# Target attention in tiles of 32 batches on 4 partitions each, with the mask loaded to 128 partitions

### Which function is being tuned?

```python
scaler = jnp.float32(D) ** 0.5
q = target_key @ W_target.T
k = jnp.einsum('bld,ed->ble', item_keys, W_item)
v = jnp.einsum('bld,ed->ble', item_values, W_value)
scores = jnp.einsum('bd,bld->bl', q, k) / scaler
scores = scores + -100000000.0 * (1.0 - mask.astype(scores.dtype))
w = jax.nn.softmax(scores, axis=1)
return jnp.einsum('bl,bld->bd', w, v)      # B, L, D = 2048, 200, 64
```

### Which lines change?

A tile is now 32 batches, each on 4 partitions with 50 items, and a load brings one tile, in runs of 12800 bytes; a round is still 128 batches and four loads each of keys and values. The mask is loaded in two pieces, round 0 and all other rounds, with one batch of each round on each of 128 partitions (runs of 800 bytes). It is scaled to the bias as it is cast, and moved to the layout of the scores by 16 products of 50 columns; VectorE reads the bias from PSUM. The weighted sums are 50 products of 64 columns for each load instead of 25 of 128, and a spread has 1600 numbers per partition instead of 800. The first targets and two weight matrices are issued by ScalarE.

```diff
-    PARTS = 8
+    PARTS = 4
     TB = P // PARTS
     LI = L // PARTS
-    ROW = LI * D
-    HT, ST, RT = 2, 4, 8
-    HALVES = RT // HT
+    RT, ST, GR = 4, 2, 2
     ROUNDS = B // (TB * RT)
     LEAD = 3
     COLS = 4
-    TM, TD = HT * TB, HT * D
     SQ = 32
     SCALE = float(D) ** -0.5
     MASKED = 100000000.0
 
-    assert COLS * TM == P and TD <= 512 and ROUNDS * RT * TB == B
-    keys_v = keys.rearrange("b (o i) d -> (b o) (i d)", o=PARTS).rearrange(
-        "(c t p) x -> c p t x", p=P, t=HT)
-    values_v = values.rearrange("b (o i) d -> (b o) (i d)", o=PARTS).rearrange(
-        "(c t p) x -> c p t x", p=P, t=HT)
-    RUN_PARTS = 8
-    RUN = RUN_PARTS * LI
-    MP = P // RUN_PARTS
-    mask_v = mask.rearrange("(r t m) (q x) -> r (m q) t x", t=RT, m=TB, x=RUN)
+    assert COLS * TB == P and RT * TB == P and RT * LI <= 512 and ROUNDS * P == B
+    keys_v = keys.rearrange("b (o i) d -> (b o) (i d)", o=PARTS).rearrange("(c p) x -> c p x", p=P)
+    values_v = values.rearrange("b (o i) d -> (b o) (i d)", o=PARTS).rearrange("(c p) x -> c p x", p=P)
+    mask_v = mask.rearrange("(r b) x -> b r x", b=P)
...
-        key_sb = [sb(f"key{j}", [P, HT, LI, D]) for j in range(HALVES)]
-        value_sb = [sb(f"value{j}", [P, HT, LI * D]) for j in range(HALVES)]
-        mask_raw = sb("mask_raw", [MP, RT, RUN], int32)
-        mask_f = sb("mask_f", [MP, RT, RUN])
-        place = sb("place", [MP, RUN_PARTS, P])
-        mask_bias = sb("mask_bias", [P, 2, ST * LI])
-        dots = sb("dots", [P, 2, ST * LI])
-        scores = sb("scores", [P, 2, ST, LI])
-        peak = sb("peak", [P, 2, SQ])
-        peak_t = sb("peak_t", [P, 2, SQ])
-        batch_peak = sb("batch_peak", [P, 2, SQ // PARTS])
-        shift = sb("shift", [P, 2, SQ])
-        weights = sb("weights", [P, 2, ST, LI])
-        weight_sum = sb("weight_sum", [P, 2, ST])
-        spread = sb("spread", [P, HALVES, LI, HT, TB])
+        key_sb = [sb(f"key{j}", [P, LI, D]) for j in range(RT)]
+        value_sb = [sb(f"value{j}", [P, LI * D]) for j in range(RT)]
+        mask_raw = sb("mask_raw", [P, ROUNDS, L], int32)
+        mask_f = sb("mask_f", [P, L])
+        place = sb("place", [P, RT, PARTS, P])
...
+        spread = sb("spread", [P, RT, LI, TB])
...
             load_keys(0, 0, True)
-            sp.dma_start(target_sb[:, 0:HEAD, :], target_head).then_inc(target_in, 16)
-            sp.dma_start(wt_sb[:, :], w_target).then_inc(weights_in, 16)
-            sp.dma_start(wi_sb[:, :], w_item).then_inc(weights_in, 16)
-            load_mask(0, True)
+            sp.dma_start(mask_raw[:, 0, :], mask_v[:, 0, :]).then_inc(mask_in, 16)
             load_keys(0, 1, True)
             sp.dma_start(target_sb[:, HEAD:, :], target_rest).then_inc(target_rest_in, 16)
             sp.dma_start(wv_sb[:, :], w_value).then_inc(wv_in, 16)
-            for j in range(2, LEAD):
-                load_keys(0, j, True)
-            load_mask(1, False)
+            load_keys(0, 2, True)
+            sp.dma_start(mask_raw[:, 1:, :], mask_v[:, 1:, :]).then_inc(mask_rest_in, 16)
...
+            nc.gpsimd.memset(place[:, :, :, :], 0.0).then_inc(place_zero, 1)
             pool.wait_ge(place_zero, 1)
-            nc.gpsimd.affine_select(out=place[:, :, :], in_=place[:, :, :], compare_op=ALU.not_equal, fill=1.0,
-                                    base=0, pattern=[[1, RUN_PARTS], [-1, P]], channel_multiplier=RUN_PARTS).then_inc(place_ready, 1)
+            nc.gpsimd.affine_select(out=place[:, :, :, :], in_=place[:, :, :, :], compare_op=ALU.not_equal,
+                                    fill=1.0, base=0, pattern=[[-PARTS * TB, RT], [1, PARTS], [-1, P]],
+                                    channel_multiplier=PARTS).then_inc(place_ready, 1)
...
-                for k in range(2):
-                    for h in range(HT):
-                        j = HT * k + h
-                        pool.wait_ge(exps_ready, RT * r + ST * k + HT * (h + 1))
+                for j in range(RT):
+                    k, h = j // ST, j % ST
+                    pool.wait_ge(exps_ready, RT * r + j + 1)
+                    if not first:
+                        pool.wait_ge(cross_ready, RT * (r - 1) + j + 1)
+                    nc.gpsimd.tensor_tensor(
+                        spread[:, j, :, :], weights[:, k, h, :].unsqueeze(2).to_broadcast([P, LI, TB]),
+                        own[:, :].unsqueeze(1).to_broadcast([P, LI, TB]), ALU.mult).then_inc(spread_ready, 1)
+                    if h == ST - 1:
                         if not first:
-                            pool.wait_ge(cross_ready, HALVES * (r - 1) + j + 1)
-                        w = weights[:, k, HT * h:HT * (h + 1), :]
+                            pool.wait_ge(denom_ready, r)
                         nc.gpsimd.tensor_tensor(
-                            spread[:, j, :, :, :].rearrange("p i t m -> p t i m"),
-                            w.unsqueeze(3).to_broadcast([P, HT, LI, TB]),
-                            own[:, :].unsqueeze(1).unsqueeze(1).to_broadcast([P, HT, LI, TB]),
-                            ALU.mult).then_inc(spread_ready, 1)
-                    if not first:
-                        pool.wait_ge(denom_ready, r)
-                    nc.gpsimd.tensor_tensor(
-                        sum_spread[:, ST * k:ST * (k + 1), :],
-                        weight_sum[:, k, :].unsqueeze(2).to_broadcast([P, ST, TB]),
-                        own[:, :].unsqueeze(1).to_broadcast([P, ST, TB]),
-                        ALU.mult).then_inc(sums_spread, 1)
+                            sum_spread[:, ST * k:ST * (k + 1), :],
+                            weight_sum[:, k, :].unsqueeze(2).to_broadcast([P, ST, TB]),
+                            own[:, :].unsqueeze(1).to_broadcast([P, ST, TB]),
+                            ALU.mult).then_inc(sums_spread, 1)
...
+            nc.vector.memset(recip[:, :], 1.0).then_inc(out_copied, 1)
...
+                        q = query[k][:, h * D:(h + 1) * D]
+                        nc.vector.tensor_tensor(key_sb[j][:, :, :], key_sb[j][:, :, :],
+                                                q.unsqueeze(1).to_broadcast([P, LI, D]),
                                                 ALU.mult).then_inc(multiplied, 1)
...
+                    if k == 0:
+                        dve.wait_ge(mask_placed, r + 1)
+                    elif not first:
                         invert(r - 1)
                     if not first:
                         dve.wait_ge(exps_ready, RT * (r - 1) + ST * (k + 1))
                     nc.vector.scalar_tensor_tensor(
                         out=scores[:, k, :, :].rearrange("p t i -> p (t i)"), in0=dots[:, k, :], scalar=SCALE,
-                        in1=mask_bias[:, k, :], op0=ALU.mult, op1=ALU.add).then_inc(masked, 1)
+                        in1=mask_ps[:, k * ST * LI:(k + 1) * ST * LI], op0=ALU.mult,
+                        op1=ALU.add).then_inc(masked, 1)
...
+            act.dma_start(target_sb[:, 0:HEAD, :], target_head).then_inc(target_in, 16)
+            act.dma_start(wt_sb[:, :], w_target).then_inc(weights_in, 16)
+            act.dma_start(wi_sb[:, :], w_item).then_inc(weights_in, 16)
...
-            def cast_mask(r, first):
-                act.wait_ge(mask_in, 16 * (r + 1))
+            def cast_mask(r, raw, first):
                 if not first:
                     act.wait_ge(mask_placed, r)
-                nc.scalar.copy(mask_f[:, :, :], mask_raw[:, :, :]).then_inc(mask_cast, 1)
-            def convert_mask(r, k, first):
-                if k == 0:
-                    act.wait_ge(mask_placed, r + 1)
-                if not first:
-                    act.wait_ge(masked, 2 * r + k - 1)
-                nc.scalar.activation(mask_bias[:, k, :], mask_ps[:, k * ST * LI:(k + 1) * ST * LI],
-                                     ACT.Copy, bias=-MASKED, scale=MASKED).then_inc(bias_ready, 1)
+                nc.scalar.activation(mask_f[:, :], raw, ACT.Copy, bias=-MASKED, scale=MASKED).then_inc(mask_cast, 1)
...
-                for x in range(RUN_PARTS):
-                    last = nc.tensor.matmul(mask_ps[:, 0:RT * LI], place[:, x, :],
-                                            mask_f[:, :, x * LI:(x + 1) * LI], start=(x == 0), stop=(x == RUN_PARTS - 1))
+                for t in range(RT):
+                    for x in range(PARTS):
+                        last = nc.tensor.matmul(mask_ps[:, t * LI:(t + 1) * LI], place[:, t, x, :],
+                                                mask_f[:, x * LI:(x + 1) * LI], start=(x == 0),
+                                                stop=(x == PARTS - 1))
...
                 for i in range(LI):
-                    q = i % COLS * TM
-                    last = nc.tensor.matmul(
-                        cross[j % 2][q:q + TM, 0:TD], spread[:, j, i, :, :].rearrange("p t m -> p (t m)"),
-                        value_sb[j][:, :, i * D:(i + 1) * D], start=(i < COLS), stop=(i >= LI - COLS))
+                    q = i % COLS * TB
```

(175 more changed lines are left out.)

22 lines of the change are left out of this document (9 added, 13 removed).

### What did one profiled run look like?

One profiled execution on the slowest core, in us unless ns is written; L12 is line 12 of the kernel. 1 busy time (PEld: TensorE's weight loads), 2 busy tenths in 40 slices (PEclk: granted clock), 3 DMA queues, 4 the chain that ended last, 5 costly groups with the idle time before them and its releaser, 6 DMA issues.

```text
span 541.3 us, 10449 instructions
## 1 busy us (share of the span) xinstructions
PE 359.3 (66%) x4051; PEld 311.4 (58%) x4051; DVE 481.8 (89%) x308; ACT 118.0 (22%) x439; POOL 108.4 (20%) x104
## 2 busy tenths in 40 slices
PE   1849576684858586684856929668386673946755
PEld 1638475674747575564745728556365563845644
DVE  0999999999999999998998989989898898888990
ACT  3411213022222203122111221212221131111202
POOL 1022203022222203122220221302222021220212
PEclk9999657576756556555656675665575576576759
DMA  8999999999999999999999999999999999999991
GB/s 308 393 417 394 416 417 381 419 383 419 396 407 418 385 417 382 417 418 380 417 381 419 416 386 419 386 419 395 408 418 386 418 387 417 416 386 417 416 400 37
DMA packets 39962, 212.61 MB, mean 393 GB/s; under 512 B 4880, under 2 KB 7056, under 8 KB 39952
## 3 DMA queue, kind: packets, MB, share of 16 engines
q1 hardware_dynamic: 37648, 211.94, 98.4%
q10 hardware_dynamic: 2304, 0.53, 0.5%
HBM read 211.93 MB, written 0.52 MB: 392 GB/s over the span
## 4 chain that ended last, share of the span: by engine, by line
DVE 47%; DMA 20%; issue 18%; SPq 6%; PE 4%; POOL 2%; ACT 1%; DVEq 0%; POOLq 0%; ACTq 0%
DVE key L252 25%; DVE dots L256 19%; DMA key<-in_r_item_keys 14%; DMA value<-in_r_item_values 5%; SPq L174 2%; POOL spread L210 2%; SPq L164 2%; PE cross L452 2%; SPq L158 1%; DMA wi_sb<-in_L_rec_W_item 1%; PE mask_ps L419 1%; DVE scores L265 1%; DVE peak L269 1%; DVE peak_t L272 1%; PE query L400 1%
## 5 line engine op out<-in xcount | busy, mean ns | idle before, releaser
L452 PE MATMUL cross<-value,spread 128*32 128x128 f32 x3200 | 184.7, 393 | 133.5 <-issue 67.9
L252 DVE TENSOR_TENSOR key<-key,query 128x3200 f32<-128x3200 f32 x64 | 222.5, 3477 | 36.2 <-DMA key<-in_r_item_keys 20.8
L452 PEld LDWEIGHTS cross<-value,spread 128*32 128x32 f32 x3200 | 153.1, 160 | 144.5 <-issue 126.3
L256 DVE TENSOR_REDUCE dots<-key 128x50 f32<-128x3200 f32 x64 | 223.1, 3486 | 2.2
L210 POOL TENSOR_TENSOR spread<-weights,own 128x800 f32<-128x800 f32 x64 | 97.7, 1548 | 423.3 <-ACT weights L343 423.3
L419 PE MATMUL mask_ps<-mask_f,place 16*128 16x200 f32 x256 | 78.8, 483 | 0.0
L419 PEld LDWEIGHTS mask_ps<-mask_f,place 16*128 16x128 f32 x256 | 70.0, 283 | 2.2
L400 PE MATMUL query<-w_query,target_rep 64*128 64x64 f32 x256 | 51.2, 363 | 26.9 <-DVE key L252 22.8
L400 PEld LDWEIGHTS query<-w_query,target_rep 64*128 64x128 f32 x256 | 46.1, 268 | 37.9 <-issue 19.3
L366 ACT COPY crossed<-cross 128x128 f32<-128x128 f32 x64 | 16.9, 264 | 227.4 <-PE cross L452 227.3
L343 ACT ACTIVATE weights<-scores,shift 128x25 f32<-128x25 f32 x128 | 38.8, 305 | 56.7 <-DVE shift L278 56.6
(11 more groups left out here) (30 smaller groups left out, 69.1 us busy)
## 6 DMA issues: line engine op xcount, KB each, us to landing
key<-in_r_item_keys SPq DMA_DIRECT2D x64, 1600.0 KB, 23.9
value<-in_r_item_values SPq DMA_DIRECT2D x64, 1600.0 KB, 26.1
mask_raw<-in_r_mask SPq DMA_DIRECT2D x16, 100.0 KB, 24.1
out<-out_sb ACTq DMA_DIRECT2D x16, 32.0 KB, 7.1
target_sb<-in_r_target_key SPq DMA_DIRECT2D x1, 384.0 KB, 9.8
target_sb<-in_r_target_key SPq DMA_DIRECT2D x1, 128.0 KB, 7.2
wt_sb<-in_L_rec_W_target SPq DMA_DIRECT2D x1, 16.0 KB, 6.5
wi_sb<-in_L_rec_W_item SPq DMA_DIRECT2D x1, 16.0 KB, 6.6
```

What stands on the lines that cost most here:

```text
L252: nc.vector.tensor_tensor(key_sb[j][:, :, :, :], key_sb[j][:, :, :, :], q.unsqueeze(2).to_broadcast([P, HT, LI, D]), ALU.mult).then_inc(mu ...
L256: nc.vector.tensor_reduce(out=dots[:, k, h * HT * LI:(h + 1) * HT * LI], in_=key_sb[j][:, :, :, :].rearrange("p t i d -> p (t i) d"), axis ...
L452: last = nc.tensor.matmul(cross[j % 2][q:q + TM, 0:TD], spread[:, j, i, :, :].rearrange("p t m -> p (t m)"), value_sb[j][:, :, i * D:(i + ...
```

### What were the times without the change?

| | before |
|---|---|
| median of 3 runs | 540.27 us (538.75 to 543.47) |
| the profiled execution's own time | 543.49 us |
| its span | 541.3 us |
| VectorE busy | 481.8 us (89%) |
| TensorE products busy, weight loads busy | 359.3 us (66%), 311.4 us (58%) |
| ScalarE busy, GpSimd busy | 118.0 us (22%), 108.4 us (20%) |
| TensorE granted clock, mean | 0.656 |
| DMA | 212.61 MB in 39962 packets, mean 393 GB/s |
| DMA rate in 40 slices of 13.5 us | 380 to 419 GB/s but for the first (308) and the last (37) |
| median from issue to landing: keys, values, mask, output | 23.9, 26.1, 24.1, 7.1 us |

### What did the forecast say?

The prediction took transfers as the limit of the steady rounds, with VectorE close behind. From 540.3 us it took 13 for the mask loads and added 5 for the longer end: 532 us, range 524 to 543.

### What happened to the run time?

Change in run time: -3.4%.

The changed kernel takes 522.75 us (median of 4 runs, 522.22 to 523.45), the kernel before, measured beside it, 540.88 us (4 runs, 538.75 to 543.47). The ratio is 0.9663 with a 95% interval of 0.9618 to 0.9709: 18 us, or 3.4%, faster. The range on record, 524 to 543 us, does not hold it.

The account below looks back on a forecast made before the run.

Parts of the forecast that it names:

- The size of the mask's cost: Mask load each round: rate dip loses 1.18 us, sixteen make 18.9 us; spreading over 128 partitions booked as minus 13 us.
- The hedge: Mask loads: a third of the 18.9 us kept as remaining, because the 800-byte runs stay short.
- The strongest way to the other side: Mask's short runs cost the same anywhere, dips move to the start, longer end gives 545 us; slower by over 1%: 0.15.
- Transfers set the pace: Steady rounds: transfers are the limit, 31.4 us a round at 418 GB/s, against about 30.6 us for VectorE.
- Longer runs worth nothing: Key and value loads: their longer runs were counted as no gain.
- The longer end: End of kernel: last two spreads' 3.05 us doubles, last two sets of products take about 1.2 us more each; plus 5 us.
- Earlier small loads, VectorE 4 us sooner: Start of kernel: earlier small loads start VectorE some 4 us sooner, which the transfers do not use.
- TensorE does more, with slack: Every round: TensorE does more, with slack if its granted clock, 0.5 at the dip, rises when busier.

### Why was the prediction wrong?

**The main cause of the measured gain.** The kernel before loaded 100 KB of mask a round to 16 neighbouring partitions, and around one such load the transfer rate fell from 418 to about 310 GB/s for 4.5 us. With only those loads (from round 1 on) sent to 128 partitions instead, in the kernel before, the time went from 540.5 to 522.9 us; the whole change gives 522.75. Writing 16 partitions spread over the memory instead of 16 in a row halved the loss a load (0.93 to 0.46 us) and took the time to 530.8 us, beside 540.0 for the 16 in a row.

**The size of the mask's cost: the step that failed.** The prediction took one dip (1.18 us) times 16 rounds, 18.9 us in all, and named the 16 partitions as the likely reason, but kept a third of the cost, as the runs stay at 800 bytes, and booked 13 us. The mechanism was right and the size was not: with only the mask loads moved the kernel took 17.6 us less. With the same 800-byte runs on 128 partitions no dip is left: the mean rate from 100 to 355 us is 418.1 GB/s, the level between the dips of before. The eight dips in that stretch lose 1.12 us each in the trace of before, and 0.93 us each in the same kernel with its masks loaded but not read. Between this last trace and the one with the masks sent to 128 partitions, lower rate accounts for 13.9 of 18.0 us; what makes the other 4 us stays open. The hedge had no row behind it.

**The other half of the miss.** The prediction of 532 us was 9 us too high; 4.6 of them are this term. Nearly all of the rest is the plus 5 us for the end with nothing set against it: all parts of the change but the mask's destination came to nothing (522.75 us with them, 522.93 without). Between these two traces the end is 2.1 us longer (15.7 for 13.6), the first product of VectorE 0.6 us earlier and its run up to the last shift 1.6 us shorter (491.2 for 492.8), of which 1.2 are waits for keys.

**The strongest way to the other side**, short runs that cost the same wherever they land with 545 us at the end, did not happen: the same short runs to 128 partitions leave no dip. The 1.5 MB of mask loaded at the start does slow the transfers (314 to 347 GB/s from 16 to 20 us in the trace after), but VectorE has keys in hand then and never waits for one.

**Transfers set the pace: right before, not after.** The prediction set VectorE's 30.6 us a round beside 31.4 us of transfers and took the transfers as the limit. After, VectorE takes 491.2 us for 16 rounds, 30.7 each, with no wait for keys; a quarter of its sums left out makes the kernel 7.6 us faster and gives 42.9 us of waits. In the kernel before with only the mask moved, at 418 GB/s and 6400-byte runs, it still waits only 1.2 us in all, and not before 467 us. So the transfers, at 31.4 us a round, fall behind by 0.7 to 0.8 us a round, but VectorE starts at 14 us only, and that lead lasts to nearly the end of the 16 rounds.

**Longer runs worth nothing: right for the time, wrong for the rate.** With its runs halved to 6400 bytes the changed kernel moves 421.0 GB/s for 427.0 and takes no longer (523.2 us). Where supply is the limit the rest of the change does count: with small mask loads to 16 partitions put back into every round, the changed kernel takes 535.1 us, 5.4 less than the kernel before. How much of that is the runs was not separated.

**The longer end: right in kind, 5 us booked and 2.9 measured.** The last two spreads went from 3.05 to 5.72 us, 2.7 for the 3.05 booked. The last two sets of products were to take 1.2 us more each, as their weight loads double in number; but at full clock 100 loads take 1.49 us where 50 took 1.45, so the doubling itself cost nearly nothing. The other set took 1.3 us more (2.75 us for its loads) because it ran at a granted clock of 0.5 (1.2 GHz), after TensorE had stood idle for 8.8 us waiting for GpSimd. These come to 4.0 us; other steps of the end are 1.1 us shorter.

**Earlier small loads, VectorE 4 us sooner: wrong.** The first product of the weight matrices starts at 9.11 us for 9.06 before. Issued by ScalarE, the small loads land no sooner. VectorE starts 1.0 us sooner (13.44 for 14.45), with four instructions in the first query group for eight. The prediction gave an earlier start no worth, as transfers would not use it; with VectorE as the limit the 1.0 us is part of the 21.0 between the two profiled spans.

**TensorE does more, with slack: held, though its busy time did not rise.** Instructions rose from 4051 to 7251, busy time fell from 359.3 to 342.8 us; no wait of VectorE for it appears in the rounds.

### What carries over to other kernels?

A transfer's price is not only its bytes and runs but where it lands: 0.05% of the bytes a load, sent to 16 neighbouring partitions, cost 3.3% of this kernel over 15 loads, mostly as the transfers queued with it slow down too. Look for windows in which the DMA share stays at 1 while GB/s falls, and match them with what lands there.

When one limit is lifted, work out the next one before adding up: here VectorE needed only 0.8 us a round less than the transfers, so of two supply gains made together (the mask's destination and the longer runs) only the first shortened the time. A lead counts too: 14 us of loads before the first product covered a shortfall of some 0.7 us in nearly all of the 16 rounds. A hedge on a term ("a third stays") needs a row of its own; the kernel with that one load moved would have given it.

### What did the runs show of the hardware?

- 102,400 bytes in 800-byte runs beside a full stream cost, beyond their own bytes, 0.93 us on partitions 0 to 15, 0.46 us on 0, 8 to 120, and nothing measurable on 128 partitions (there with one run to a partition instead of eight).
- The steady rate depends a little on the length of runs: 421.0 GB/s with 6400 bytes and 427.0 with 12800, 1.4%. The Trainium skill, "DMA: Bandwidth & Descriptors", section "Why small descriptors are slow (HBM only)", gives a fixed overhead of about 3 cycles a packet on beats of 32 bytes; for 200 and 400 beats that is an estimated 0.7% between the two. The trace agrees in direction and shows twice as much as that overhead alone.
- Products of 128x32 weights with 64 columns take half the time of those with 128 columns: at granted clock 0.5, 100 weight loads took 2.75 us where 50 took 2.74, at full clock 1.49 for 1.45. Twice the instructions at half the columns were free.
- SyncE's issues of value loads took a median of 3.42 us in the kernel before and 0.42 us with only the mask moved, at the same 39962 packets, though there too many take 3 us and more from 352 us on. In the changed kernel with less work on VectorE the key loads land as late as in the kernel before (24.3 and 23.9 us) with 23360 packets, and the median issue takes 0.33 us. So neither the number of packets nor the wait in the queue makes an issue long by itself; the two together did here, and why is not shown.
